# Linear-attention and expert layer: odd chunks' outputs moved to a second PSUM bank, two partition groups further round

## The diff under test

`pt_bank` and `ot_bank` become the two halves of one tensor, `ot_pt`. Even chunks' outputs go to bank 0, odd chunks' to bank 1, which holds the turned probabilities at other times, at partitions 32 * ((r + 2) % 4). The matmuls of the two chunks are interleaved, the state part follows the values part, and the event `o_first` between them is gone. The eviction is three activations; two of them put the odd chunks' halves back by 64 partitions. `turn_probs` waits for the first of the eviction's two counts. The same changes of order are made in the steps of the last blocks.

```diff
-        pt_bank = ctx.enter_context(nc.psum_tensor("pt_bank", [P, 512], f32))
-        ot_bank = ctx.enter_context(nc.psum_tensor("ot_bank", [P, 512], f32))
+        ot_pt = ctx.enter_context(nc.psum_tensor("ot_pt", [P, 2, 512], f32))
...
-                nc.scalar.activation(OTs[u // 2][:, 2 * (u % 2):2 * (u % 2) + 2, :],
-                                     ot_bank[:, 0:2 * P].rearrange("p (a b) -> p a b", a=2),
+                groups = slice(2 * (u % 2), 2 * (u % 2) + 2)
+                for to, at in ((0, 2 * D), (2 * D, 0)):
+                    ins = nc.scalar.activation(OTs[u // 2][to:to + 2 * D, groups, C:2 * C],
+                                               ot_pt[at:at + 2 * D, 1, 0:2 * C].rearrange("p (g q) -> p g q", g=2), ACT.Copy)
+                ins.then_inc(ot_evac.sem, 1)
+                nc.scalar.activation(OTs[u // 2][:, groups, 0:C], ot_pt[:, 0, 0:2 * C].rearrange("p (g q) -> p g q", g=2),
                                      ACT.Copy).then_inc(ot_evac.sem, 1)
...
                 exp(t, 3)
+                k_evac(n, 0)
                 ot(t, 2)
-                k_evac(n, 0)
                 k_evac(n, 1)
...
                 if k == 0:
                     pe.wait_ge(a_masked.sem, t.next(-1).value(a_masked, 0))
+                elif t.next(-2).exists:
+                    pe.wait_ge(ot_evac.sem, t.next(-2).value(ot_evac, 6))
...
-                pe.wait_ge(w_ready.sem, t.value(w_ready, u - 1) if u else t.value(w_ready, back=1))
+                pe.wait_ge(ot_evac.sem, t.value(ot_evac, 2 * (u - 1)))
...
-                pe.wait_ge(ot_evac.sem, t.value(ot_evac, u - 1))
+                pe.wait_ge(ot_evac.sem, t.value(ot_evac, 2 * (u - 1) + 1))
...
-                def intra(cc):
-
-                    rows = slice(C * cc, C * cc + C)
-                    for gl in range(2):
+                for gl in range(2):
+                    for r in range(4):
+                        h, pair = 4 * (2 * half + gl) + r, 2 * (r // 2) + gl
+                        for cc in range(2):
+                            rows, part = slice(C * cc, C * cc + C), D * ((r + 2 * cc) % 4)
+                            nc.tensor.matmul(ot_pt[part:part + D, cc, gl * C:(gl + 1) * C], V[rows, tile, h * D:(h + 1) * D],
+                                             WT[u % 2][rows, pair, C * (r % 2):C * (r % 2) + C],
+                                             start=(gl == 0), stop=False, skip_group_check=True)
+                for gl in range(2):
+                    for cc in range(2):
+                        c, g = 2 * tile + cc, 2 * half + gl
                         for r in range(4):
...
-                intra(0).then_inc(o_first.sem, 1)
...
-                pe.wait_ge(o_first.sem, t.value(o_first, u))
-                apart(pe, pe_apart)
-                intra(1).then_inc(ot_filled.sem, 1)
+                            part = D * ((r + 2 * cc) % 4)
+                            last = nc.tensor.matmul(ot_pt[part:part + D, cc, gl * C:(gl + 1) * C], R[D * r:D * r + D, c, g, :],
+                                                    QD[D * r:D * r + D, g, c * C:(c + 1) * C],
+                                                    start=False, stop=(gl == 1), skip_group_check=True)
+                last.then_inc(ot_filled.sem, 1)
...
                 project(n, 1, wk, k_filled, ("Ka", "Kb"), parts=(0,))
+                outputs(t, 2)
                 project(n, 1, wq, q_filled, ("Qa", "Qb"), parts=(0,))
-                outputs(t, 2)
                 turn_probs(t, 3)
                 project(n, 1, wk, k_filled, ("Ka", "Kb"), parts=(1,))
                 outputs(t, 3)
                 values(n, 0, chunks=(0,))
+                values(n, 1, chunks=(0,))
                 turn_out(t, 1)
                 project(n, 1, wq, q_filled, ("Qa", "Qb"), parts=(1,))
-                values(n, 1, chunks=(0, 1))
+                values(n, 1, chunks=(1,))
                 values(n, 0, chunks=(1, 2))
```

More of the change, by code:

```diff
@@ L305, in phase_tokens @@
         w_ready = event("w_ready", 4)
-        o_first = event("o_first", 4)
         ot_filled = event("ot_filled", 4)
-        ot_evac = event("ot_evac", 4)
+        ot_evac = event("ot_evac", 8)
         at_filled = event("at_filled", 2)
@@ L344, in phase_tokens @@
                 "GU1": (gu_ready, 1), "GU2": (gu_ready, 2), "DN0": (out_ready, 0), "DN1": (out_ready, 1)}
-        XT_BANK = (sa[:, 0, :], pt_bank[:, :])
+        pt_bank = ot_pt[:, 1, :]
+        XT_BANK = (sa[:, 0, :], pt_bank)
         S_COLS, A_COLS = slice(0, 4 * C), slice(4 * C, 8 * C)
-        COUNTS = ot_bank[0:E, 2 * P:2 * P + TB]
+        COUNTS = ot_pt[0:E, 0, 2 * P:2 * P + TB]
         def bank_of(job):
@@ L801, in _ @@
             exp(Turn(0, 62), 3)
+            k_evac(Turn(0, 63), 0)
             ot(Turn(0, 62), 2)
-            k_evac(Turn(0, 63), 0)
             k_evac(Turn(0, 63), 1)
@@ L1004, in outputs @@
                 apart(pe, pe_apart)
-                def intra(cc):
-                    rows = slice(C * cc, C * cc + C)
-                    for gl in range(2):
-                        for r in range(4):
[L1011 to L1016, removed]
@@ L1032, in turn_out @@
+                last.then_inc(ot_filled.sem, 1)
             def turn_out(t, tile):
                 b = take(f"ATr{tile}", t)
-                pe.wait_ge(ot_evac.sem, t.value(ot_evac, 2 * tile + 1))
+                pe.wait_ge(ot_evac.sem, t.value(ot_evac, 2 * (2 * tile + 1) + 1))
                 for g in range(KC):
@@ L1216, in _ @@
             project(Turn(0, 63), 1, wk, k_filled, ("Ka", "Kb"), parts=(0,))
+            outputs(Turn(0, 62), 2)
             project(Turn(0, 63), 1, wq, q_filled, ("Qa", "Qb"), parts=(0,))
-            outputs(Turn(0, 62), 2)
             turn_probs(Turn(0, 62), 3)
@@ L1222, in _ @@
             values(Turn(0, 63), 0, chunks=(0,))
+            values(Turn(0, 63), 1, chunks=(0,))
             turn_out(Turn(0, 62), 1)
             project(Turn(0, 63), 1, wq, q_filled, ("Qa", "Qb"), parts=(1,))
-            values(Turn(0, 63), 1, chunks=(0, 1))
+            values(Turn(0, 63), 1, chunks=(1,))
             values(Turn(0, 63), 0, chunks=(1, 2))
@@ L1420, in weights @@
                     dve.wait_ge(ot_filled.sem, t.value(ot_filled, back=1))
-                v.tensor_tensor(WT[u % 2][:, :, :], pt_bank[:, :].rearrange("p (n k) -> p n k", k=P), AM[u % 2][:, :, :],
+                v.tensor_tensor(WT[u % 2][:, :, :], pt_bank.rearrange("p (n k) -> p n k", k=P), AM[u % 2][:, :, :],
                                 ALU.add).then_inc(w_ready.sem, 1)
```

## The program it belongs to

```python
intra = jnp.einsum('bhnck,bhnke->bhnce', jax.nn.softmax(scores, axis=-1), vc)
...
def step(S, inp):
    q_t, k_t, v_t, a_t = inp
    inter_t = jnp.einsum('bhd,bhde->bhe', q_t, S)
    S = a_t[..., None] * S + k_t[..., None] * v_t[..., None, :]
    return (S, inter_t)
...
out = (inter + intra).transpose(0, 2, 1, 3).reshape(B, Lp, dim)
```

## Baseline

| what | value |
|---|---|
| median of 3 runs | 4340.91 us (4339.37 to 4340.94) |
| the profiled execution's own time | 4342.68 us |
| its span | 4341.0 us |
| TensorE matmul busy | 4240.5 us, 98% of the span |
| VectorE busy | 3483.0 us, 80% |
| ScalarE busy | 2287.1 us, 53% |
| in 2000 to 2500 us: TensorE, VectorE, ScalarE busy | 499.40, 404.20, 253.61 us |
| granted TensorE clock there | 1.00 |
| `outputs`, values part (line 1013) | 8192 instructions, median 216 ns each |
| `outputs`, state part (line 1025) | 8192 instructions, median 214 ns each |
| `ot` (line 653) | 256 instructions, median 384 ns each |

### Profiler output for the unedited kernel

The page is one execution under the profiler, slowest core; times in us unless marked ns, Lnnn a source line. Parts: engine busy times, 40 slices in busy tenths (PEclk is TensorE's granted clock), DMA queues, the critical chain, the costliest instruction groups (busy, mean ns, idle before and its releaser), DMA issues. The chain is left out here.

```text
span 4341.0 us, 181791 instructions
## 1 busy us (share of the span) xinstructions
PE 4240.5 (98%) x73868; PEld 3806.6 (88%) x73868; DVE 3483.0 (80%) x7674; ACT 2287.1 (53%) x7515; POOL 1344.5 (31%) x1266
## 2 busy tenths in 40 slices
PE   7999999999999999999999999999999599999998
PEld 6888888888888888888888888888888499999998
DVE  6878888877877887888888787888877588888887
ACT  4555554544444555555554544445454166666665
POOL 2222222222222222222222222222222266666666
PEclk8999999999999999999999999999999699999999
DMA  2111111101111111110110011000010399999997
GB/s 73 34 39 34 34 33 38 34 34 33 38 33 33 34 34 36 37 33 34 33 39 33 34 34 38 33 34 33 34 39 29 130 258 268 270 267 269 267 269 187
DMA packets 195674, 357.24 MB, mean 82 GB/s; under 512 B 17856, under 2 KB 94016, under 8 KB 194992
## 3 DMA queue, kind: packets, MB, share of 16 engines
q1 hardware_dynamic: 161488, 268.55, 18.6%
q0 software_dynamic: 33632, 79.73, 8.3%
HBM read 242.95 MB, written 107.50 MB: 81 GB/s over the span
## 5 line engine op out<-in xcount | busy, mean ns | idle before, releaser
L521 POOL TENSOR_TENSOR RI<-PV,AL 128x512 f32<-128x512 f32 x64 | 78.3, 1223 | 2547.7 <-DVE PV L1349 2547.7
L645 ACT ACTIVATE PR<-PR,MX 128x64 f32<-128x64 f32 x2048 | 680.8, 338 | 0.0
L855 PE MATMUL bank<-XBh,wsguh 128*128 128x256 f32 x1536 | 444.1, 289 | 0.0
L2023 PE MATMUL ebank<-XH,WH 128*128 128x256 f32 x1536 | 431.5, 281 | 6.9 <-DVE XL L2105 6.9
L856 PE MATMUL bank<-XBl,wsguh 128*128 128x256 f32 x1536 | 431.1, 281 | 0.0
L857 PE MATMUL bank<-XBh,wsgul 128*128 128x256 f32 x1536 | 430.7, 280 | 0.0
L2023 PE MATMUL ebank<-XH,WL 128*128 128x256 f32 x1536 | 429.9, 280 | 0.0
L2023 PE MATMUL ebank<-XL,WH 128*128 128x256 f32 x1536 | 429.8, 280 | 0.0
L645 ACT ACTIVATION_READ_ACCUMULATOR PR<-PR,MX 128x1 f32 x2048 | 391.9, 191 | 0.0
L2098 DVE TENSOR_TENSOR WL<-WS,WH 128x768 fp32r<-128x768 f32 (+1 forms) x455 | 370.8, 839 | 16.2
L653 ACT ACTIVATE OTs<-ot_bank 128x256 f32<-128x256 f32 x256 | 97.5, 381 | 504.3 <-PE ot_bank L1013 504.3
(11 more groups left out here) (231 smaller groups left out, 13325.7 us busy)
## 6 DMA issues: line engine op xcount, KB each, us to landing
WS<-in_L_ffn_w_gate_dram SPq DMA_DIRECT2D x65, 768.0 KB
WS<-in_L_ffn_w_up_dram SPq DMA_DIRECT2D x65, 768.0 KB
WS<-in_L_ffn_w_down_dram SPq DMA_DIRECT2D x65, 768.0 KB
norm_rows<-XR SPq DMA_DIRECT2D x64, 576.0 KB, 3.5
X<-in_L_attn_x_dram SPq DMA_DIRECT2D x64, 512.0 KB, 3.7
out_dram<-X SPq DMA_DIRECT2D x64, 512.0 KB, 3.0
CR<-token_counts,count_at POOLq DMA_INDIRECT x136
XG<-norm_rows,row_at POOLq DMA_INDIRECT x132
```

The costliest lines, as they stand in the source:

```text
L521: nc.gpsimd.tensor_tensor(inverse[:, :, 0:half], PV[:, :, :], running[:, :, HC:half:-1], ALU.mult).then_inc(folded.sem, 1)
L645: ins = nc.scalar.activation(PR[b][:, j, :], PR[b][:, j, :], ACT.Exp, bias=MX[b][:, j:j + 1], scale=1.0, accum_out=SU[b][:, j:j + 1])
L855: nc.tensor.matmul(out, sh, mh, start=first, stop=False)
L2023: last = nc.tensor.matmul(bank[HID[m]][:, a * CAP:(a + 1) * CAP], w, x[odd][:, c, :], start=(c == 0 and i == 0), stop=(c == KC - 1 and i = ...
```

## On the chip

The edit saved 2.6% of the run time.

| what | before | after |
|---|---|---|
| median of 4 runs each | 4340.92 us | 4226.61 us (4224.97 to 4227.55) |
| ratio, 95% interval | | 0.9737 (0.972 to 0.9754) |
| the profiled execution's own time, its span | 4342.68, 4341.0 us | 4226.32, 4224.6 us |
| one block, mean of 55 in the trace | 52.31 us | 50.46 us |
| the four `outputs` calls of a block, mean | 5.21 us | 3.30 us |

The account below looks back on a forecast made before the run. The prediction took TensorE to bound the token blocks. From 4340.92 us, 143 us saved in `outputs` less 20 us given back for waits led to 4218 us, range 4185 to 4285.

Parts of the forecast that it names:

- main term: `outputs`, four calls in each of 64 blocks: 0.56 us less a call, 143 us in all.
- 0.74 us (in place of 1.30) for the new call: One `outputs` call: two pieces of about 0.37 us, 0.74 us in place of 1.30.
- eight tiles that follow each other before one repeats: `outputs` matmuls: eight tiles instead of four before one repeats, as in `scores`, whose starts are 7 ns apart.
- step of 14 ns: `outputs` before the change: 16 instructions start over 0.22 us and 32 over 0.44 us, 14 ns apart.
- one end of a piece, 0.14 us, less: `outputs`: each of three pieces ends with about 0.14 us of drain; the change takes out one drain.
- 20 us for waits: At `x2t`, some blocks wait 0.1 to 0.3 us; with VectorE at 81%, 20 us is given back.
- the longer eviction for hidden: Eviction of `outputs`: three activations, about 0.35 us more of ScalarE each time, which idles there for up to 3.6 us.
- The danger that the prediction priced at 0.8 us a block: If paired tiles don't overlap: eviction, turned probabilities and `x2t` wait 0.8 us a block, 51 us, about 4356 us; slower 0.06.

## Review

### Why the prediction held in its main term, and which steps missed

The main cause is shown: the matmuls of the attention outputs run on eight tiles of the array instead of four, with two banks to write, and in two pieces (runs of one tile shape) instead of three. One call, 64 small matmuls, went from 1.29 to 0.79 us, a block's four calls from a mean of 5.21 to 3.30 us in the trace, 122 us in 64 blocks; the kernel gained 114 us. The parts of the 0.50 us were taken apart on the chip. The overlap in the part that multiplies with the state gives 0.18 us: with the odd chunks in their own bank but not turned by two groups, that piece alone went back from 0.40 to 0.58 us and the kernel took 4267.7 us. Joining the two pieces that multiply with the values gives 0.31 us: with the values of the two chunks apart, around the state part, the call took 1.10 us and the kernel 4299.9 us. About 0.14 us of the 0.31 is one end of a piece less, by an estimate from the time between a piece's last start and the next piece, and the rest is overlap. Whether the second bank is needed for this was not tried.

The Trainium skill's page "TensorEngine Tiling (Array Packing)", section "Key Properties", says that different tiles can run matmuls in parallel and that changing the tiling mode drains the engine. The traces agree: 32 starts in about 0.25 us instead of 0.44, and some 0.14 us at each end of a piece, with or without a semaphore event between the pieces.

Step by step. The prediction took 0.74 us (in place of 1.30) for the new call, from `scores`, whose 32x32 part has eight tiles and two banks; measured were 0.78 to 0.79. The saving was sized at 143 us, and the call's median gives 0.50 x 256 = 128 us. That term was right in kind and 12% too large.

It explained the speed by eight tiles that follow each other before one repeats. This step was too narrow. With the whole even chunk before the odd one, so that the four tiles of a chunk repeat before another chunk's come, a call took 0.88 us and the kernel 4247.7 us; by the prediction's reasoning it would have been 1.16 us and some 4320. What counts is that the piece holds work for eight tiles, much less that neighbours differ. The prediction's step of 14 ns was an average, too: four instructions started 7 ns apart, and a tile took its next one 56 ns after the one before, so eight tiles at 7 ns leave no pause.

It counted one end of a piece, 0.14 us, less. That held: with a third piece put back, and no event beside it, each of the three pieces again ended with about 0.14 us.

It gave back 20 us for waits, at the transposes of the normalised rows and through VectorE's load. This step failed: over 54 blocks the rows were ready at least 0.17 us before use, and TensorE did not wait there, though VectorE was busy 85% of the time in 2000 to 2500 us. About 14 us were given back elsewhere, in stops of TensorE around the first and second outputs call of a block (18 us in all, 4 before the change), which the prediction did not have. All of the longer ones end 1.2 to 1.6 us after a transfer of the instruction queue has ended, so they go with the supply of instructions; as no run changed that supply, the cause is not shown further than this. That the sum, 4218 us, came within 9 us of 4226.6 is in part luck: a saving 15 us too large stands against a give-back of about the right size for the wrong reason.

It held the longer eviction for hidden because ScalarE idles there. The result agrees, the size and the reason do not. The eviction took 0.82 us of ScalarE instead of 0.38, so 0.44 more where 0.35 was expected. And with the calls in the order of before, ScalarE was idle for 2.6 us ahead of that eviction and the kernel took 4306.2 us, because TensorE asked for the evicted bank at once and lost 0.87 us a block there, and 0.38 us more ahead of the second transpose of the outputs. The moved calls hide the eviction: without them about 77 of the 114 us would be lost. They are no second source of the gain, for in the kernel before, with the old order, the trace shows no wait at either place. The danger that the prediction priced at 0.8 us a block was real, and larger, 1.25 us; the new orders are what kept it away.

### What to carry to other kernels

When small matmuls are the limit, count the distinct tiles and banks that one run of the same tile shape holds, and compare the mean step between starts with another stage of the same kernel: here 14 ns against 7 ns told the gain of a call to within 12%. Join pieces of one tile shape, since each change cost 0.14 us. When a bank gets a second use, look for its next user in the stream and put independent work in between: the freedom of the evicting engine says nothing about its latency, which in the old order took back two thirds of this gain. Where TensorE stops without a releaser, look at the instruction queue's transfers just before.

### What the runs showed of the hardware that was not expected

- TensorE overlapped two runs of 16 matmul instructions on different tiles although they followed each other in the program: 27 of 32 had started 0.2 us after the first, against 16 in the kernel before, with one set of four tiles, and 28 with the sets interleaved. It did not do so over a change of tile shape.
- In the traces of the changed kernel and of its four variants the same blocks counted from the first (5, 10, 15, 20, 25) lose 0.5 us or more in stops of TensorE for which the profile names, but for one in block 5, no releaser, though they come at other times (block 10 begins at 617.7 us after the change, at 628.6 us with three pieces). Two stops of one block lie 126 matmul instructions apart, and both lie one instruction later every fifth block. So the stops go with the place in the stream of instructions and not with the time. Each of the 112 steps in the six traces that exceed their median by over 0.25 us ends 1.2 to 1.6 us after a 16 KB transfer of the instruction queue has ended. So the supply of instructions is very likely what TensorE waits for; no run changed it.
